# Retention layer with a quantised gate: opening loads reordered, first weights as float32, first slots interleaved

## What was changed

Three parts. (1) All opening loads but one are issued from the sync queue, slot by slot: x tiles 0 to 3, the first head's weights, a quarter of the cosine and sine table (whose layout becomes one block per group), x tiles 4 to 7, small tables; x tiles 8 to 11 behind the swap of unit 0, x tiles 12 to 15 and the remaining masks behind the swap of unit 1. (2) The first head's weights arrive as float32 in memory not yet used and are cast by ScalarE and VectorE, half each. The second head's weights are requested in GpSimd's turn 1 instead of 0. (3) In units 0 to 2 VectorE's statistics and normalisation of the next group are interleaved with the rotation, mask and output work, and TensorE's and ScalarE's x tiles are moved by one fill. A Silu is issued ahead of the first copies on ScalarE.

```diff
     def sync(s):
...
-        for i in range(4):
-            s.dma_start(out=x0[:, i, :], in_=d_x[128 * i:128 * i + 128, :]).then_inc(s_x0[i], 16)
-        s.dma_start(out=cs[:, :], in_=d_cs).then_inc(s_cs, 16)
-        for i in range(4, 8):
-            s.dma_start(out=x0[:, i, :], in_=d_x[128 * i:128 * i + 128, :]).then_inc(s_x0[i], 16)
-        s.dma_start(out=msk[:, :], in_=d_msk).then_inc(s_msk, 16)
-        for i in range(8, NT):
-            s.dma_start(out=x0[:, i, :], in_=d_x[128 * i:128 * i + 128, :]).then_inc(s_x0[i], 16)
+        x_loads(s, 0)
+        s.dma_start(out=wqk_f, in_=d_wqk[0]).then_inc(s_wf[0], 16)
+        for k in range(2):
+            s.dma_start(out=wvg_f[:, 2048 * k:2048 * k + 2048], in_=d_wvg[0][:, 2048 * k:2048 * k + 2048]
+                        ).then_inc(s_wf[1 + k], 16)
+        s.dma_start(out=cs[:, 0:1024], in_=d_cs[:, 0:1024]).then_inc(s_cs[0], 16)
+        x_loads(s, 1)
+        s.dma_start(out=cols, in_=d_cols).then_inc(s_col, 16)
+        s.dma_start(out=idf, in_=d_id).then_inc(s_col, 16)
+        s.dma_start(out=msk[:, 0:384], in_=d_msk[:, 0:384]).then_inc(s_msk[0], 16)
         for u in range(NU):
...
+            if u == 0:
+                s.dma_start(out=cs[:, 1024:4096], in_=d_cs[:, 1024:4096]).then_inc(s_cs[1], 16)
+                x_loads(s, 2)
+            if u == 1:
+
+                s.wait_ge(s_cA, 2)
+                s.wait_ge(s_cD, 2)
+                x_loads(s, 3)
+                s.dma_start(out=msk[:, 384:3072], in_=d_msk[:, 384:3072]).then_inc(s_msk[1], 16)
...
     def gpsimd(g):
...
-        g.dma_start(out=wqk[0], in_=d_wqk[0].rearrange("p (c f) -> p c f", c=8)).then_inc(s_wqk[0], 16)
-        g.dma_start(out=wvg[0], in_=d_wvg[0].rearrange("p (c f) -> p c f", c=8)).then_inc(s_wvg[0], 16)
...
             if u < 3:
                 for i in range(4 * u + 4, 4 * u + 8):
+                    if u >= 1 and i == 4 * u + 7:
+
+                        factor(2 * u - 1)
                     rstd(i)
-            if u >= 1:
+                if u == 1:
+                    head_weights(g, 1)
+            elif u >= 1:
                 factor(2 * u - 1)
...
     def vector(v):
...
         x_group(0)
+        v.wait_ge(s_wf[0], 16)
+        v.tensor_copy(wqk[0][:, 4:8, :], wqk_f[:, 1024:2048].rearrange("p (c f) -> p c f", c=4)
+                      ).then_inc(s_cD, 1)
+        v.wait_ge(s_wf[1], 16)
+        v.tensor_copy(wvg[0][:, 0:4, :], wvg_f[:, 0:2048].rearrange("p (c f) -> p c f", c=4)
+                      ).then_inc(s_cD, 1)
+
+        stats(4)
+        stats(5)
+        normalise(4)
+        v.wait_ge(s_cs[0], 16)
+        rope_cos(0)
+        normalise(5)
+        stats(6)
+        stats(7)
+        normalise(6)
+        rope_sin(0)
+        normalise(7)
...
+        for u in range(1, 3):
             a = u - 1
+            i = 4 * u + 4
+            mask(2 * a)
+            keys(a)
+            stats(i)
+            floor(4 * a)
+            floor(4 * a + 1)
+            rope_cos(u)
+            mask(2 * a + 1)
+            normalise(i)
+            ztile(4 * a)
+            ztile(4 * a + 1)
+            stats(i + 1)
+            stats(i + 2)
+            normalise(i + 1)
+            rope_sin(u)
+            floor(4 * a + 2)
+            floor(4 * a + 3)
+            normalise(i + 2)
+            stats(i + 3)
+            ztile(4 * a + 2)
+            ztile(4 * a + 3)
+            normalise(i + 3)
...
     def scalar(s):
...
-        for i in range(4):
+        s.wait_ge(s_init, 2)
+
+        s.activation(ep[:, 32:33], hlf[:, 0:1], AF.Silu)
+        for i in range(3):
             x_tile(i)
-        s.wait_ge(s_init, 2)
+        s.wait_ge(s_wf[0], 16)
+        s.copy(wqk[0][:, 0:4, :], wqk_f[:, 0:1024].rearrange("p (c f) -> p c f", c=4)).then_inc(s_cA, 1)
+        x_tile(3)
+        s.wait_ge(s_wf[2], 16)
+        s.copy(wvg[0][:, 4:8, :], wvg_f[:, 2048:4096].rearrange("p (c f) -> p c f", c=4)
+               ).then_inc(s_cA, 1)
...
     def tensor(t):
...
+            fill(u, 3)
             if u < 3:
                 x_tile(4 * u + 4)
-            fill(u, 3)
-            if u < 3:
-                x_tile(4 * u + 5)
...
```

More of the change, by code:

```diff
@@ L60, in _host_tables @@
     _TABLES = dict(
-        cs=np.ascontiguousarray(np.concatenate([cos, sin], axis=1).astype(ml_dtypes.bfloat16)),
+        cs=np.ascontiguousarray(np.stack([cos.reshape(128, 4, 512), sin.reshape(128, 4, 512)], axis=2)
+                                .reshape(128, 2 * S).astype(ml_dtypes.bfloat16)),
         msk=np.ascontiguousarray(msk.reshape(128, H * 384).astype(ml_dtypes.bfloat16)),
@@ L88, in transposes_in_order @@
         if u < 3:
-            uses += [("x", 4 * u + 4), ("x", 4 * u + 5), ("x", 4 * u + 6)]
+            uses += [("x", 4 * u + 4), ("x", 4 * u + 5)]
         if u >= 2:
@@ L92, in transposes_in_order @@
         if u < 3:
-            uses.append(("x", 4 * u + 7))
+            uses += [("x", 4 * u + 6), ("x", 4 * u + 7)]
         if rhs_block(u - 1) is not None:
@@ L134, in build_nc @@
     sw_r = sb("sw_r", 4096, U8)
-    rq = sb("rq", 8 * 1024, BF16)
+    rq_r = sb("rq_r", 16384, U8)
     rsb = sb("rsb", 1024, F32)
@@ L164, in build_nc @@
     cs = cs_r.bitcast(BF16)
+    rq = rq_r.bitcast(BF16)
     g2 = cs_r.bitcast(BF16).rearrange("p (s f) -> p s f", s=4)
@@ L174, in build_nc @@
     gt = sw_r.bitcast(F32).rearrange("p (s f) -> p s f", s=2)
+    wqk_f = rq_r[:, 0:8192].bitcast(F32)
+    wvg_f = zt_r[:, 49152:65536].bitcast(F32)
     btab = cols[:, 0:H * NT]
@@ L206, in build_nc @@
     s_col = sem("columns_in")
-    s_cs = sem("cos_sin_in")
-    s_msk = sem("masks_in")
+    s_cs = [sem("cos_sin_in0"), sem("cos_sin_in")]
+    s_msk = [sem("masks_in0"), sem("masks_in")]
+    s_wf = [sem("wqk_f32_in"), sem("wvg_f32_in0"), sem("wvg_f32_in1")]
+    s_cA = sem("weights_cast_act")
+    s_cD = sem("weights_cast_dve")
     s_wqk = [sem("wqk_in0"), sem("wqk_in1")]
@@ L252, in build_nc, with x_loads @@
     s_fot = sem("out_tile")
+    def x_loads(s, tg):
+        for i in range(4 * tg, 4 * tg + 4):
+            s.dma_start(out=x0[:, i, :], in_=d_x[128 * i:128 * i + 128, :]).then_inc(s_x0[i], 16)
     def sync(s):
-        for i in range(4):
-            s.dma_start(out=x0[:, i, :], in_=d_x[128 * i:128 * i + 128, :]).then_inc(s_x0[i], 16)
-        s.dma_start(out=cs[:, :], in_=d_cs).then_inc(s_cs, 16)
-        for i in range(4, 8):
-            s.dma_start(out=x0[:, i, :], in_=d_x[128 * i:128 * i + 128, :]).then_inc(s_x0[i], 16)
-        s.dma_start(out=msk[:, :], in_=d_msk).then_inc(s_msk, 16)
-        for i in range(8, NT):
-            s.dma_start(out=x0[:, i, :], in_=d_x[128 * i:128 * i + 128, :]).then_inc(s_x0[i], 16)
+        x_loads(s, 0)
[8 more added lines that the diff above has]
+        s.dma_start(out=msk[:, 0:384], in_=d_msk[:, 0:384]).then_inc(s_msk[0], 16)
         for u in range(NU):
@@ L299, in sync, with head_weights @@
         s.wait_ge(s_out[1], 32 * (NT // 2))
+    def head_weights(g, h):
+        p = h % 2
+        g.dma_start(out=wqk[p], in_=d_wqk[h].rearrange("p (c f) -> p c f", c=8)).then_inc(s_wqk[p], 16)
+        g.dma_start(out=wvg[p], in_=d_wvg[h].rearrange("p (c f) -> p c f", c=8)).then_inc(s_wvg[p], 16)
     def gpsimd(g):
@@ L328, in gpsimd @@
         for u in range(NU + 1):
[L329 to L338, removed]
+            if u % 4 == 0 and 4 <= u < 28:
+                g.wait_ge(s_fill, 6 * u)
+                head_weights(g, u // 4 + 1)
             if u >= 29:
@@ L427, in cs_of @@
         def cs_of(u, k):
-            o = S * k + 512 * (u % 4)
+            o = 1024 * (u % 4) + 512 * k
             return cs[:, o:o + 512].unsqueeze(1).to_broadcast([128, 2, 512])
@@ L527, in vector @@
         x_group(0)
+        v.wait_ge(s_wf[0], 16)
[15 more added lines that the diff above has]
+        normalise(7)
         v.wait_ge(s_col, 32)
-        for u in range(NU + 1):
+        v.wait_ge(s_cs[1], 16)
+        v.wait_ge(s_msk[0], 16)
+        for u in range(1, 3):
             a = u - 1
[L531 to L541, removed]
+            i = 4 * u + 4
[20 more added lines that the diff above has]
+            normalise(i + 3)
+        for u in range(3, NU + 1):
+            a = u - 1
+            if u == 5:
+                v.wait_ge(s_msk[1], 16)
+            mask(2 * a)
+            keys(a)
+            if u == NU:
+                quantise(2)
+            floor(4 * a)
+            floor(4 * a + 1)
             if u < NU:
@@ L546, in vector @@
                 ffn_drain(0)
[L547 to L550, removed]
-            if u < 3:
-                x_group(u + 1)
+            mask(2 * a + 1)
+            ztile(4 * a)
+            ztile(4 * a + 1)
             if u < NU:
@@ L556, in vector @@
                 ffn_drain(1)
-            if a >= 0:
-                floor(4 * a + 2)
-                floor(4 * a + 3)
+            floor(4 * a + 2)
+            floor(4 * a + 3)
             side(u)
@@ L572, in vector @@
                 quantise(3)
-            if a >= 0:
```

(27 more changed lines are left out.)

## The program it belongs to

```python
xn = _layernorm(x)                                  # x: (8, 2048, 1024)
q, k, v, g = xn @ wq, xn @ wk * KEY_DIM ** -0.5, xn @ wv, xn @ wg
# 8 heads: key dim 128, value dim 256
qr = q * cos + _rotate_every_two(q) * sin
kr = k * cos + _rotate_every_two(k) * sin
qk = jnp.einsum('bhik,bhjk->bhij', qr, kr) * mask[None]
qk = qk / jnp.clip(jnp.abs(qk.sum(-1, keepdims=True)), 1.0, None)
out = jnp.einsum('bhij,bhjd->bihd', qk, vr)
out = out * rsqrt(mean(out * out) + EPS)
s = (silu(g) * out) @ wo
x = x + s * silu(int8_matmul(quantise(xn), quantise(rhs)))
```

## The kernel as it stood

| | |
|---|---|
| time, median of 3 runs | 700.29 us (699.91 to 800.72) |
| the profiled execution | 701.37 us |
| span of its slowest core (core 3) | 699.6 us; the cores range from 685.3 us |
| TensorE matmul busy | 616.8 us (88%) |
| VectorE / ScalarE / GpSimd busy | 361.7 / 286.5 / 140.8 us |
| TensorE busy from 0 to 110 us | 55.5 us |
| TensorE busy from 160 to 680 us | 498.99 of 520 us |
| mean granted TensorE clock of core 3 | 0.972 |
| bytes moved | 65.74 MB |

### Profiler output for the unedited kernel

The page is one execution under the profiler, slowest core; times in us unless marked ns, Lnnn a source line. Parts: engine busy times, 40 slices in busy tenths (PEclk is TensorE's granted clock), DMA queues, the critical chain, the costliest instruction groups (busy, mean ns, idle before and its releaser), DMA issues.

```text
span 699.6 us, 11937 instructions; the slowest of 8 cores (685.3 to 699.6 us)
## 1 busy us (share of the span) xinstructions
PE 616.8 (88%) x3568; PEld 322.3 (46%) x3568; DVE 361.7 (52%) x715; ACT 286.5 (41%) x739; POOL 140.8 (20%) x216
## 2 busy tenths in 40 slices
PE   0464768899979979998998999999989999999997
PEld 0232434445535545554554554555544444444443
DVE  4253673266557655647657566566564433434321
ACT  1241435445636545454554555455553222212110
POOL 2220331111111111111121121112221222222223
PEclk9988889999999999999999999999999999999999
DMA  8992000712521261261262153126571223323211
GB/s 182 287 263 79 1 15 16 136 46 80 104 89 47 63 161 28 68 122 61 61 136 77 45 126 101 46 66 163 99 191 28 76 86 101 115 76 105 91 46 75
DMA packets 22988, 65.74 MB, mean 94 GB/s; under 512 B 2960, under 2 KB 3216, under 8 KB 21776
## 3 DMA queue, kind: packets, MB, share of 16 engines
q1 hardware_dynamic: 18080, 47.98, 21.5%
q0 software_dynamic: 4416, 16.78, 14.2%
q10 hardware_dynamic: 432, 0.23, 0.1%
HBM read 64.98 MB, written 8.39 MB: 105 GB/s over the span
## 4 chain that ended last, share of the span: by engine, by line
PE 74%; DMA 13%; DVE 5%; issue 3%; ACT 2%; SPq 2%; POOL 0%; DVEq 0%; POOLq 0%; ACTq 0%
PE psP L772 25%; PE psO L939 16%; PE psP L769 13%; DMA sw_r<-qk_r 10%; PE psP L854 8%; PE psT L736 5%; DMA zt_r<-x_tm 3%; PE psO L818 3%; PE psS L835 2%; SPq L270 1%; PE psO L811 1%; PE psC L784 1%; ACT xn_r L599 1%; DVE sw_r L441 1%; DVE zs L422 1%
## 5 line engine op out<-in xcount | busy, mean ns | idle before, releaser
L772 PE MATMUL psP<-wt_r,xn_r 128*128 128x512 bf16 x1024 | 250.8, 389 | 0.0
L772 PEld LDWEIGHTS psP<-wt_r,xn_r 128*128 128x128 bf16 x1024 | 99.7, 100 | 98.0 <-issue 9.0
L769 PE MATMUL psP<-xn_r,wt_r 128*128 128x512 bf16 x512 | 124.1, 387 | 5.4 <-ACT xn_r L599 5.4
L939 PE MATMUL psO<-xn_r,zt_r 128*128 128x512 bf16 x512 | 114.9, 379 | 0.0
L319 POOL TENSOR_TENSOR ep<-ep 128x2 f32<-128x2 f32 x64 | 23.2, 362 | 365.6 <-DVE ep L413 365.6
L632 ACT CAST vt<-psP 128x256 bf16<-128x256 f32 x128 | 47.8, 373 | 114.1 <-PE psP L772 85.3
L623 ACT CAST qk_r<-psP 128x512 bf16<-128x512 f32 x64 | 37.6, 587 | 100.3 <-PE psP L769 100.3
L939 PEld LDWEIGHTS psO<-xn_r,zt_r 128*128 128x128 bf16 x512 | 49.6, 98 | 57.3
L769 PEld LDWEIGHTS psP<-xn_r,wt_r 128*128 128x128 bf16 x512 | 48.9, 99 | 58.6 <-issue 9.9
L357 POOL TENSOR_TENSOR wt_r<-sw_r,wt_r 128x512 f32<-128x512 f32 x32 | 40.4, 1262 | 125.2 <-DVE sw_r L584 125.2
L736 PE MATMUL psT<-idb,stg 128*128 128x128 bf16 x320 | 28.0, 238 | 42.1 <-DVE stg L385 39.5
(11 more groups left out here) (67 smaller groups left out, 633.4 us busy)
## 6 DMA issues: line engine op xcount, KB each, us to landing
zt_r<-x_tm SPq DMA_DIRECT2D x16, 512.0 KB, 28.1
wt_r<-wvg POOLq DMA_DIRECT2D x8, 1024.0 KB, 13.1
sw_r<-qk_r SPq DMA_DIRECT2D x64, 128.0 KB, 2.4
xs<-x_tm SPq DMA_DIRECT2D x16, 512.0 KB, 3.5
wt_r<-x_tm SPq DMA_DIRECT2D x16, 512.0 KB, 3.8
out<-wt_r SPq DMA_DIRECT2D x32, 256.0 KB, 2.0
wt_r<-wqk POOLq DMA_DIRECT2D x8, 512.0 KB, 6.7
xs<-rhsT SPq DMA_DIRECT2D x8, 512.0 KB, 3.5
```

Of the source, the lines that this page charges most:

```text
L769: ins = t.matmul(b[:, 0:512], wqk[h % 2][:, c, 128 * k:128 * k + 128], xnT[:, tg, c, :], start=(c == 0), stop=(c == NC - 1))
L772: ins = t.matmul(b[:, 0:512], xnT[:, tg, c, 128 * (k - 2):128 * (k - 2) + 128], wvg[h % 2][:, c, :], start=(c == 0), stop=(c == NC - 1))
L939: ins = t.matmul(ps_o[n % 3][:, 0:512], zT[:, c, 128 * i:128 * i + 128], wo[:, c, 512 * hf:512 * hf + 512], start=(c == 0), stop=(c == 15))
```

## On the chip

The kernel now needs 2.8% less time.

The changed kernel took 682.28 us against 701.15 us for the kernel before on the same chip (medians), a ratio of 0.972 with a 95% interval of 0.965 to 0.979: about 19 us less. The medians take in one execution of each kernel (800.72 and 697.64 us) in which a die ran at a lower granted clock, and the ratio does not. The profiled execution took 684.26 us, its slowest core (core 6) spans 682.5 us.

The account below looks back on a forecast made before the run. TensorE was taken to bound the kernel from 140 us on, and loads and their order before that. Gains of 21 and 13 us less 8 us given back made 26 us: 674 us predicted, range 660 to 689 us.

Parts of the forecast that it names:

- 21 us gained at the first scores: At unit 1's first scores: start near 39 instead of 60 us, the earlier first projection included, less about 2 us for casts.
- 7.25 MB ahead of the swap: On the sync queue before the first swap: at 207 GB/s and 2 us of start, they land at 37 us.
- The forecast of 39 us: First scores of the attention: they follow near 39 us instead of 60, after the loads land at 37 us.
- The interleaved order makes units 1 and 2 about 19 us each, limited by VectorE: 13 us gained: Units 1 and 2, which took 51.5 us together: about 19 us each with the interleaved order, 13 us gained.
- 8 us given back: Units 1 and 2: second head's weights and last x tiles load there and delay swaps, about 8 us lost.
- The rival of 702 us: Opening loads: x tiles and float32 weights come no sooner, swaps 1 and 2 wait 15 us each; within 2%, chance 0.11.

## Looking back

### Why the prediction was right, and which term was wrong

**The main cause.** The kernel is 19 us faster because the first scores of the attention start 17.0 us earlier (59.38 to 42.36 us as means of the cores), and TensorE bounds all that follows. Three things in front of them changed. First, the first swap of q and k halves no longer queues behind the late x tiles: when those loads, with the rest of the tables, were put back ahead of it, it took 18.26 instead of 3 us, the scores started at 58.3 us and the ratio went from 0.972 to 0.990. Second, unit 0 starts earlier, because x tiles 0 to 3 come before the weights: when the first weights were cast in the transfer and requested first again, the first projection went from 20.0 to 29.7 us, the scores to 49.4 us and the ratio to 0.980. Third, in unit 0 VectorE takes the statistics of the next tiles ahead of the rotation. No run undid this alone, but two kernels whose first projection stays near 30 us differ by it: with the late x tiles moved in the kernel before, the scores followed 23.7 us later (at 54.05 us), and with the changed kernel's order 19.7 us later (at 49.38 us). These two also differ in the order of the tables and in when the second head's weights are requested, so the 4 us are put down to VectorE's order by its timeline and not by an experiment. The gains do not add up from single changes: the late x tiles alone gained 5.3 us at the scores, and the rest of the change without their late place gained 1.1.

**"21 us gained at the first scores": right in mechanism, a little large.** It was 17.0. The arithmetic behind it did not hold: 7.25 MB ahead of the swap, at 207 GB/s, were to land at 37 us and the swap with them. The 7.25 MB take the weights as float32, but the 207 GB/s, read in the kernel before, count the casting transfers at their bf16 size; at the float32 size the rate there was about 333 GB/s, and the changed kernel moved 313. The swap had landed at 30 us. What held unit 1 back until 38.3 us on the profiled core was the work on x tiles 4 to 7: tile 4 came at 24.07 us, and four tiles through VectorE, GpSimd, TensorE and ScalarE took 14 us. The forecast of 39 us was near the 42.4 measured by luck: the loads were done earlier than forecast, and VectorE's work on the tiles, which the sum left out, took their place.

The Trainium skill (DMA: Bandwidth & Descriptors, "Queues, rings and completion order") says that each transfer engine takes a ring's descriptors in order. The traces agree: the first swap's transfer of 128 KB took 15.98 us with x tiles 8 to 15 ahead of it on the same queue, 18.26 us with these, the float32 weights and all tables ahead, and 3 us in the changed kernel, with x tiles 8 to 15 behind it.

**"The interleaved order makes units 1 and 2 about 19 us each, limited by VectorE: 13 us gained": the step that failed.** They took 24.4 and 24.3 us as means of the cores, and with the interleaving of these units undone the whole kernel had a ratio of 0.970 against 0.972. It is worth 1.1 us over the two units. Of the 3.4 us that these units did gain, 2.3 came without it: in the kernel before, TensorE had just waited 6.3 us for the swap, and from unit 1's first scores to its second ones took 6.5 us; with the new loads and no interleaving it took 4.4.

VectorE alone was not the limit. It is busy for 14.6 of the 25.9 us of unit 2 on the slowest core, and its largest wait is for TensorE's scores. VectorE's waits in unit 2 of the changed kernel (engine line, what for: us in total, times, longest):

```profile
DVE scb L423 <- PE psC L860: 6.7, 2, 6.5
DVE stg L410 <- POOL sm L341: 1.6, 2, 1.2
DVE ep L438 <- ACT sqj L699: 1.1, 2, 0.8
```

The unit is a loop through all the engines: projections, outputs and their factors, statistics, normalised tile, transpose, copy, next projection. When half of the statistics were left out, VectorE had 4.6 us less work in the two units, and they took 2.9 us less: its work is on the loop for a part of each unit. The interleaving split TensorE's one stop of 6 us into shorter ones of 1.2 to 2.9 us at the hand-overs. As means of the cores over both units, TensorE stood idle 2.6 us less than without it, and its matmuls took 1.6 us more, because more of them ran at half clock: after the last waits of unit 1 the first projection of unit 2 took 3.3 to 3.6 us on every core, and 1.9 us at most with the interleaving undone. In unit 2 it cost most on the slowest core, where the clock was 0.83 and nothing was gained. Throw-away matmuls in those waits brought unit 2 to a clock of 1.00 and from 24.3 to 23.2 us as means of the cores (25.9 to 23.2 us on the slowest), and both units together from 48.7 to 45.5 us, with the same order of VectorE's work. Even so it is not 19 us: the rest is the length of the loop.

The Trainium skill (TensorE: Matmul & The Clock Gate, "Wait — 56ns, not 53.3ns?") gives 426.7 and 215.7 ns from one 512-column matmul to the next at 1.2 and at 2.4 GHz. The traces agree within 2%: in the changed kernel, at half clock, 89.31 to 92.68 us for eight, 421 ns each, and at full clock 109.95 to 111.68 us in the kernel before, 216 ns each.

**"8 us given back": did not happen.** The last x tiles and the second head's weights do load in units 1 and 2, but on the profiled core the swaps of units 1 and 2 landed within 3 us of their issue, and on no core did VectorE wait for them. In the changed kernel TensorE's waits between 38 and 110 us have no transfer among them:

```profile
PE psT L802 <- DVE stg L410: 8.3, 5, 2.9
PE psP L843 <- ACT xn_r L658: 3.7, 3, 1.2
PE psT L802 <- ACT xn_r L658: 2.7, 2, 1.4
```

The forecast took its price from a swap that meets a weight load in unit 4, where a unit is 12.9 us long. That delay is in both kernels (10.75 us before, 10.22 us after), so the change pays nothing for it.

**The sum.** 21 + 13 - 8 = 26 us was forecast; 17.0 + 3.4 - 0 = 20.4 us was measured at unit 3 and 19 us in the whole time. The terms 13 and 8 were both wrong, and their difference of 5 us was near the 3.4 measured: that is luck, and with the 21 that was 4 us too large it kept the time in the range. The rival of 702 us assumed that x tiles and weights would come no sooner and that swaps 1 and 2 would wait 15 us each; the first projection started 10 us sooner, and VectorE never waited for those swaps.

### What to carry to other kernels

When an opening has several gates in series (first operands, a small transfer behind bulk loads, the order of an engine's work), opening one shows only a part: find for each gate when it would open if the others were open. Issue a small transfer that work depends on ahead of the bulk loads that nothing needs yet, and let the loads that the first work needs have the transfer engines to themselves. Before a rate of one kernel is used for another, look at how its bytes were counted. An engine that is busy for 14.6 of 26 us is not by itself the bound of that stretch, however long the block of its work in front of a wait looks; follow the loop through the engines. Before a long stop of TensorE is split into several short ones, count what the granted clock takes, on every core, because the idle time saved can come back as slower matmuls.

### What the runs showed of the hardware

- The profile counts a float32-to-bf16 casting transfer at its bf16 size. With the first head's weights cast in the transfer or loaded as float32, 64.98 MB were read, but 65.74 and 67.31 MB were counted as moved. Between 10 and 20 us the kernels with casting transfers show 204 to 207 GB/s and the changed one 313, at shares of 1.01 to 1.05; at the float32 size the first two read about 332 GB/s.
- Two queues in use at once share the transfer engines unevenly: beside the casting transfers (77% of the engines' time between 10 and 20 us) x tile 3 came at 22.5 us, and with the sync queue alone VectorE had it at 13.3 us. Casting the 3 MB of weights on VectorE and ScalarE cost these 0.68 and 1.23 us, and 1.05 and 1.90 us.
- The granted clock of TensorE also falls where no single wait is long, and not on every core: in unit 2 of the changed kernel no wait was over 1.5 us on any core, yet on the slowest one the projection at 82.37 us took 3.23 us and the one at 89.31 us 3.57 us, at a clock of 0.83, while six cores with the same waits had 0.90 to 0.93. About 1 us of throw-away matmuls in each wait kept it at 1.00 on all eight.
